# Attention in two batches of 16 key blocks in place of three of 11, 11 and 10, with the row maxima re-ordered

## The chip, the cores and the metric

The kernel runs on one core of one Trainium2 chip. The metric is the device time of one execution in microseconds (us), the lower the better. Five engines work side by side and meet only at semaphores: TensorE (PE; its weight loads are PEld), VectorE (DVE), ScalarE (ACT), GpSimd (POOL) and SyncE (SP, which here only issues DMAs).

## The reference

Two layers on a 512 x 64 x 64 map, that is 512 channels by 4096 positions:

```python
x = x + attention(group_norm(x))     # 8 heads of 64 channels, 4096 tokens
#   q, k, v = 1x1 convolutions;  AA = sum(q*q)
#   sim  = -(AA[i] + AA[j] - 2 q_i.k_j) * 64**-0.5
#   out  = softmax(sim) @ v, then a 1x1 convolution
x = x + mexican_hat_convolution_over_channels(group_norm(x))
```

Nearly all the work is the attention: 8 heads, each with 4096 x 4096 scores.

## The kernel before

**Projection.** Group norm, then v, then q and k in 32 steps (`project_tensor`): a step makes 512 columns of q and k for a pair of heads with 24 matmuls, two more for the sums of squares, and a few "early" maxima.

**Attention.** Heads go in 4 pairs, queries in 8 chunks of 512, so there are 32 tiles. A tile goes over 32 key blocks `jt` of 128 keys. For a block and a head, TensorE makes the scores with four matmuls of 64 rows by 512 columns (three of them split products for precision, the fourth adds `k_ext` x `q_ext`, the squares and the row maximum); ScalarE turns them into probabilities (`p_probs`, 16 slots: 12 in a, 4 in b); TensorE multiplies them with v (`times_v`, float32, two records a matmul, accumulated in `out_ps`). GpSimd adds up the denominators: 19 adds on the engine itself (`p_den_pool`) and 12 by DMA (`p_den_dma`) a tile. Heads 0 and 1 use the two halves of the array's rows for the scores, and the two halves of its columns for the values, and run at the same time.

**Batches.** TensorE does not alternate block by block: it makes the scores of a batch of blocks, then their values. `BATCHES` gives first block and count.

**Slots.** In a batch's score phase, each block has five slots a head: four score matmuls and one *maximum ahead*. A maximum ahead is one matmul (`L1165`) of q and k for a *later* tile, whose 128 x 512 result VectorE adds to and maximises into `run_max` (`maximum_of`, `L214`; `L213` for block 0). `MAX_SLOTS` says in which slots each head has its maximum; in the last slot both heads have one. Batches 0 and 1 take the maxima of the next tile, the last batch those of the tile after it; so the last tile has no maxima, and the last batch of the tile before has none either.

**Ring and late banks.** PSUM has 8 banks: 4 for scores (two blocks, two heads), 3 as a ring for maxima, 1 for the output. A maximum's matmul waits until VectorE has read what the bank held three uses before. The last two maxima of a batch go into score banks instead (`late_bank`), which are free once ScalarE has read them, so at the end of a score phase up to five maxima may be unread.

**Turn.** After the last maxima of a tile, VectorE transposes and reduces `run_max` and also the previous tile's denominators (`row_maxima`, `fold_denominators`) into `parts`; TensorE turns `parts` with one small matmul (`turn`, `L1202`), VectorE reads it back (`copy_maxima`, `L1350`; `read_denominators`, `L1379`), and SP stores the row as `q_ext` (`load_r`) for the next tile. VectorE's order in a tile is: maxima of batch 0, `sum_denominators` (`L1360`, `L1364`), maxima of batch 1, fold (`L1371`), row maxima (`L1337`, `L1341`), then the two reads, maxima of batch 2, `invert`. The turn stands ahead of batch 2's scores.

**Start and end.** The maxima of tile 0, and those of tile 1 that a last batch would have taken, are made in the projection's steps (`early_in`, `L657`), with the same ring of three banks. In the last tile ScalarE also rounds the output weights (`L1301`) ahead of the exponentials of `BATCHES[1][0]`. After the last values, the output projection's first chunk runs (`L992`), then the last turn, which waits for the last tile's denominators.

## Time and profile before

| | |
|---|---|
| median of 3 runs | 2624.29 us (2621.17 to 2630.67) |
| profiled execution, its own time | 2623.64 us |
| its span, first to last instruction | 2621.8 us |
| granted TensorE clock, mean | 0.996 |
| busy, of the span | PE 98%, DVE 71%, ACT 50%, POOL 74% |
| attention, tiles 0 to 30 | 336.20 to 2391.26 us |
| last tile | 2391.26 to 2458.55 us |

All times in the rows are from the profiled execution. A row of a timeline gives the start, the length, the engine, the line and the operation, `xN` the number of instructions merged into it, and in brackets the idle time before it with what ended it. Lengths of matmuls are modelled and overlap; the starts are the better measure.

### The profile page before, as it was taken

To read this page: it belongs to the slowest core of one execution; us is meant where nothing else is said; L and a number is where in the kernel's file an instruction comes from. 1 tells how busy PE (TensorE), PEld (TensorE's weight loads), DVE (VectorE), ACT (ScalarE), POOL (GpSimd) and SP (SyncE) were. 2 spreads that over 40 slices of the span, in tenths; PEclk is the share of its full clock that TensorE was granted. 3 is DMA by queue.
4 is the path that set the end of the run, shared out by engine and by line. 5 is a ranking of instruction groups with operands and counts; after the bars stand their busy time and mean duration, and the time that the engine had idled before them with its cause. 6 is when DMAs were issued, how large, how long until landed. Compare 5 with 4: busy or idle time off the path is not lost. (4 is left out here: it accounts for less than half of the span.)

```text
span 2621.8 us, 45702 instructions
## 1 busy us (share of the span) xinstructions
PE 2558.9 (98%) x16296; PEld 1688.5 (64%) x16296; DVE 1874.1 (71%) x2687; ACT 1313.6 (50%) x2428; POOL 1928.0 (74%) x1097
## 2 busy tenths in 40 slices
PE   4999999999999999999999999999999999999997
PEld 3888866666666666666666666666666666665575
DVE  6357577778777777778877777777777777782567
ACT  3344455555555555555555555555555555555313
POOL 1022468988878888988888988888889888888504
PEclk9999999999999999999999999999999999999999
DMA  5374565555567655555666555556665555555643
GB/s 187 97 219 166 197 189 109 125 117 118 117 137 175 151 121 117 117 123 119 142 167 157 122 113 124 115 118 141 164 163 121 113 119 118 114 114 121 170 162 128
DMA packets 192059, 361.10 MB, mean 138 GB/s; under 512 B 50402, under 2 KB 71584, under 8 KB 191840
## 3 DMA queue, kind: packets, MB, share of 16 engines
q0 software_dynamic: 55296, 201.35, 37.9%
q1 hardware_dynamic: 136544, 156.90, 18.3%
q8 instruction: 129, 2.11, 0.3%
q14 instruction: 90, 0.74, 0.1%
HBM read 97.48 MB, written 59.24 MB: 60 GB/s over the span
## 5 line engine op out<-in xcount | busy, mean ns | idle before, releaser
L214 DVE SCALAR_TENSOR_TENSOR p_run_max<-banks,p_aa_col,p_run_max 128x512 f32<-128x512 f32 x1984 | 1324.5, 743 | 385.9 <-PE banks L1165 345.7
L1283 ACT ACTIVATE p_probs_a<-banks 128x512 f32<-128x512 f32 x1536 | 826.7, 598 | 707.6 <-PE banks L1222 675.6
L1222 PE MATMUL banks<-p_q_hl,p_k_hl 64*128 64x512 f32 x6144 | 1156.9, 393 | 3.9 <-ACT p_probs_a L1283 3.4
L1436 POOL TENSOR_TENSOR p_den_pool<-p_den_pool,p_probs_a 128x1024 f32<-128x1024 f32 x384 | 984.6, 2564 | 23.1
L1222 PEld LDWEIGHTS banks<-p_q_hl,p_k_hl 64*128 64x128 f32 x6144 | 845.7, 184 | 141.9 <-issue 58.6
L1165 PE MATMUL banks<-p_q_max,p_k_max 64*128 64x512 f32 x1964 | 719.7, 406 | 0.8 <-DVE p_run_max L214 0.8
L1222 PE MATMUL banks<-p_q_ext,p_k_ext 64*128 64x512 f32 x2048 | 699.1, 389 | 0.0
L1232 PE MATMUL banks<-p_probs_a,p_v 128*64 128x512 f32 x3072 | 685.8, 595 | 0.0
L1436 POOL TENSOR_TENSOR p_den_pool<-p_den_pool,p_probs_b 128x1024 f32<-128x1024 f32 x192 | 498.3, 2596 | 9.2
L1232 PEld LDWEIGHTS banks<-p_probs_a,p_v 128*64 128x64 f32 x3072 | 212.1, 137 | 413.4 <-issue 394.0
L1445 POOL DMA_DIRECT2D p_den_dma<-p_probs_a x288 | 252.9, 878 | 239.8 <-ACT p_probs_a L1283 76.9
L1222 PEld LDWEIGHTS banks<-p_q_ext,p_k_ext 64*128 64x128 f32 x2048 | 367.8, 184 | 20.0
L1165 PEld LDWEIGHTS banks<-p_q_max,p_k_max 64*128 64x128 f32 x1964 | 346.4, 184 | 49.0 <-ACT p_probs_b L1283 7.6
L1283 ACT ACTIVATE p_probs_b<-banks 128x512 f32<-128x512 f32 x512 | 278.0, 596 | 17.1 <-PE banks L1222 1.9
L1232 PE MATMUL banks<-p_probs_b,p_v 128*64 128x512 f32 x1024 | 230.6, 592 | 0.0
L587 POOL TENSOR_TENSOR p_sq_lo<-p_sq,p_sq_hi 128x512 fp32r<-128x512 f32 x32 | 41.4, 1293 | 223.0 <-ACT p_sq_hi L475 222.8
L1232 PEld LDWEIGHTS banks<-p_probs_b,p_v 128*64 128x64 f32 x1024 | 73.6, 137 | 146.2 <-issue 137.0
L1290 ACT ACTIVATE p_out_raw<-banks 128x512 f32<-128x512 f32 x32 | 19.2, 599 | 253.4 <-PE banks L1232 253.4
L1360 DVE TENSOR_TENSOR p_den_sum<-p_den_dma,p_den_pool 128x1024 f32<-128x1024 f32 x32 | 77.5, 2423 | 35.1 <-DMA p_den_dma<-p_probs_b 35.1
L676 PE MATMUL banks<-p_xn_hi,p_w_hi 128*128 128x512 f32 x256 | 99.7, 389 | 0.0
L676 PE MATMUL banks<-p_xn_lo,p_w_hi 128*128 128x512 f32 x256 | 99.6, 389 | 0.0
L676 PE MATMUL banks<-p_xn_hi,p_w_lo 128*128 128x512 f32 x256 | 99.6, 389 | 0.0
(121 smaller groups left out, 1823.5 us busy)
## 6 DMA issues: line engine op xcount, KB each, us to landing
p_den_dma<-p_probs_a POOLq DMA_DIRECT2D x320, 512.0 KB, 4.4
p_den_dma<-p_probs_b POOLq DMA_DIRECT2D x64, 512.0 KB, 4.9
q_scratch<-p_qk_st SPq DMA_DIRECT2D x32, 512.0 KB, 2.7
k_scratch<-p_qk_st SPq DMA_DIRECT2D x32, 512.0 KB, 2.7
p_k_hl<-k_scratch SPq DMA_DIRECT2D x32, 512.0 KB
p_q_hl<-q_scratch SPq DMA_DIRECT2D x32, 512.0 KB, 5.1
p_half<-x_in SPq DMA_DIRECT2D x8, 1024.0 KB, 11.4
v_scratch<-p_v_st SPq DMA_DIRECT2D x32, 256.0 KB, 2.2
```

What stands on the lines that cost most here:

```text
L214: return nc.vector.scalar_tensor_tensor(out=run_max[:, h, :], in0=scored, scalar=own, in1=run_max[:, h, :], op0=ALU.add, op1=ALU.max)
L587: nc.gpsimd.tensor_tensor(sq_lo[:, :], sq[:, :], sq_hi[:, :].bitcast(F32), ALU.subtract).then_inc(sq_lo_done, 1)
L676: last = nc.tensor.matmul(acc[:, (2 * s + kind) % 4, :], (w_lo if term == 2 else w_hi)[:, m % 2, kind, c, :], (xn_lo if term == 1 else xn_ ...
L1165: return nc.tensor.matmul(out, k_max[rows, jt * P:(jt + 1) * P], q_max[rows, slot, :], start=True, stop=True)
L1222: last = nc.tensor.matmul(scores[:, jt % 2, h, :], weight, moving, start=(term == 0), stop=(term == 3))
L1232: last = nc.tensor.matmul(out_ps[h * D:(h + 1) * D, :], v_sb[:, jt, h * D:(h + 1) * D], prob(jt)[:, h, :], start=(jt == 0), stop=(jt == JT ...
L1283: nc.scalar.activation(prob(jt)[:, h, :], scores[:, jt % 2, h, :], ACT.Exp, scale=0.25).then_inc(probs_ready, 1)
L1290: nc.scalar.mul(out_raw[:, tile % 2, :], out_ps[:, :], -1.0).then_inc(out_copied, 1)
L1360: nc.vector.tensor_tensor(den_sum[:, :, :], den_dma[:, slot, :, :], den_pool[:, slot, :, :], ALU.add).then_inc(den_summed, 1)
L1436: nc.gpsimd.tensor_tensor(den_pool[:, slot, :, :], before, prob(jt), ALU.add).then_inc(pool_added, 1)
L1445: nc.gpsimd.dma_start(den_dma[:, slot, :, :], prob(jt), accum_op=ALU.add).then_inc(dma_added[slot], 16)
```

## The change

The 32 blocks go in two batches of 16. The slots of the maxima are new: head 1's maxima run one block ahead of head 0's, so that the two last maxima of a batch, which go into score banks, are both head 0's (blocks 14 and 15). VectorE takes them in that order (`TAKE_ORDER`). The turn moves from ahead of the last batch's scores into the values of batch 0, ahead of their last block. VectorE's `sum_denominators`, `fold_denominators` and `row_maxima` now follow one another after batch 0's maxima. The early maxima for tile 1 become 32 in place of 20, five a step in place of three. The names of counts (`taken_before`, `taken_early`) follow.

```diff
-BATCHES = ((0, 11), (11, 11), (22, 10))
+BATCHES = ((0, 16), (16, 16))
 LAST = len(BATCHES) - 1
+TURN_JT = BATCHES[LAST][0] - 1
-MAX_SLOTS = {11: ((4, 9, 14, 19, 25, 31, 37, 43, 48, 52), (0, 5, 10, 15, 21, 27, 33, 39, 45, 50)),
-             10: ((4, 9, 14, 19, 25, 31, 37, 42, 47), (0, 5, 10, 15, 21, 27, 33, 39, 44))}
+MAX_SLOTS = {16: ((4, 10, 16, 22, 27, 33, 39, 45, 51, 57, 63, 69, 74, 77, 78, 79),
+                  (0, 2, 7, 13, 18, 24, 30, 36, 42, 47, 53, 59, 65, 70, 76, 78))}
+TAKE_ORDER = {n: [(0, 1)] + [pair for i in range(n - 1) for pair in ((i + 1, 1), (i, 0))] + [(n - 1, 0)]
+              for n in MAX_SLOTS}
...
-                early_in[LAST_PASS + 1 + (2 * i + 1 - h) // 3].append(len(early_uses))
+                early_in[LAST_PASS + 1 + (2 * i + 1 - h) // 5].append(len(early_uses))
...
-                    uses += [("max", tile, b, i, h) for i in range(blocks - 1) for h in (1, 0)]
+                    uses += [("max", tile, b, i, h) for i, h in TAKE_ORDER[blocks][:-2]]
...
-        def late_bank(b, h):
-            return scores[:, sum(BATCHES[b]) % 2, h, :]
+        def late_bank(b, i):
+            first, blocks = BATCHES[b]
+            return scores[:, (first + blocks) % 2, i - (blocks - 2), :]
+        def late(b, i, h):
+            return h == 0 and i >= BATCHES[b][1] - 2
...
-                if i == BATCHES[b][1] - 1:
-                    wait(pe, probs_ready, 2 * (JT * tile + sum(BATCHES[b]) - 2) + h + 1)
-                    out = late_bank(b, h)
+                if late(b, i, h):
+                    which = i - (BATCHES[b][1] - 2)
+                    wait(pe, probs_ready, 2 * (JT * tile + sum(BATCHES[b]) - 2) + which + 1)
+                    out = late_bank(b, i)
...
-                    if b == LAST:
-                        turn(tile + 1)
                     scored, maxima = [0, 0], [0, 0]
                     for i in range(5 * blocks):
-                        for h in (1, 0) if i == 5 * blocks - 1 else (0, 1):
-                            if i in MAX_SLOTS[blocks][h] or i == 5 * blocks - 1:
+                        for h in (1, 0) if i >= 5 * blocks - 2 else (0, 1):
+                            if i in MAX_SLOTS[blocks][h]:
...
                     for jt in range(first, first + blocks):
+                        if jt == TURN_JT:
+                            turn(tile + 1)
                         times_v(tile, jt)
...
             def maxima(tile, b):
                 later, first = taken_in(b)
-                for i in range(BATCHES[b][1]):
-                    for h in (1, 0):
-                        count = taken(tile, b, i, h)
-                        wait(dve, max_ready, count)
-                        if first + i == 0:
-                            wait(dve, max_turned, tile + later)
-                        else:
-                            wait(dve, max_read, count - 2)
+                for i, h in TAKE_ORDER[BATCHES[b][1]]:
+                    wait(dve, max_ready, taken(tile, b, i, h))
+                    if first + i == 0:
+                        wait(dve, max_turned, tile + later)
+                    else:
+                        wait(dve, max_read, taken(tile, b, i - 1, h) if i else taken_before(tile, b))
```

## Rows read from the trace of the kernel before

**Rows 1.** Stretch of tiles 0 to 30: length, busy us (instructions) by engine, clock, DMA.

```profile
336.20:2391.26 2055.06, 2054.24 (x13930) 1297.92 (x13930) 1556.51 (x2209) 1090.61 (x2016) 1763.05 (x988) 1.00 0.58 130
```

**Rows 2.** Waits over the span: who, for whom, us in total, times, longest.

```profile
ACT p_probs_a L1283 <- PE banks L1222: 675.6, 155, 10.2
...
DVE p_run_max L214 <- PE banks L1165: 345.7, 122, 7.8
```

**Rows 3.** Timeline of TensorE in one tile: where phases begin.

```profile
1222.03 0.49 PE L1222 MATMUL banks<-p_q_hl,p_k_hl 64*128 64x512 f32 x1
...
1235.13 1.08 PE L1232 MATMUL banks<-p_probs_a,p_v 128*64 128x512 f32 x4
...
1244.62 0.38 PE L1202 MATMUL banks<-p_neg_ident,p_parts 128*64 128x128 f32 x2
1244.93 0.50 PE L1222 MATMUL banks<-p_q_hl,p_k_hl 64*128 64x512 f32 x1
...
1256.88 5.37 PE L1232 MATMUL banks<-p_probs_a,p_v 128*64 128x512 f32 x24
...
1265.61 0.50 PE L1222 MATMUL banks<-p_q_hl,p_k_hl 64*128 64x512 f32 x1
```

**Rows 4.** Timeline of VectorE in the same tile.

```profile
1214.62 5.23 DVE L1360 TENSOR_TENSOR p_den_sum<-p_den_dma,p_den_pool 128x1024 f32<-128x1024 f32 x1
...
1222.57 0.75 DVE L214 SCALAR_TENSOR_TENSOR p_run_max<-banks,p_aa_col,p_run_max 128x512 f32<-128x512 f32 x1 [1.44 <-PE banks L1165]
1223.49 13.92 DVE L214 SCALAR_TENSOR_TENSOR p_run_max<-banks,p_aa_col,p_run_max 128x512 f32<-128x512 f32 x21 [0.17 <-PE banks L1165]
1237.32 1.21 DVE L1371 TENSOR_REDUCE p_parts<-p_run_turned 128x32 f32<-128x1024 f32 x1
1238.67 1.25 DVE L1337 STREAM_TRANSPOSE p_run_turned<-p_run_max 128x1024 f32<-128x1024 f32 x1
1239.95 1.22 DVE L1341 TENSOR_REDUCE p_parts<-p_run_turned 128x32 f32<-128x1024 f32 x1
```

**Rows 5.** Timeline of TensorE: last maxima of batch 1's score phase.

```profile
1234.17 0.50 PE L1165 MATMUL banks<-p_q_max,p_k_max 64*128 64x512 f32 x1
...
1234.74 0.45 PE L1165 MATMUL banks<-p_q_max,p_k_max 64*128 64x512 f32 x2
```

**Rows 6.** Line L1360: ns minimum/median/maximum over the 32 tiles.

```profile
L1360 DVE TENSOR_TENSOR p_den_sum<-p_den_dma,p_den_pool x32: 1211/2043/5232, 419.3 to 2472.2; 128x1024 f32<-128x1024 f32 x32
```

**Rows 7.** Timeline of ScalarE in the last tile, where no maxima run.

```profile
2392.49 11.44 ACT L1283 ACTIVATE p_probs_a<-banks 128x512 f32<-128x512 f32 x22 [0.51 <-PE banks L1222]
2412.26 1.23 ACT L1301 CAST p_w_hi<-p_w_raw 128x512 fp32r<-128x512 f32 x2 [8.32 <-DMA p_w_raw<-wo_t]
```

**Rows 8.** Timeline of TensorE: first matmuls of two adjacent projection steps with three maxima.

```profile
302.46 0.39 PE L676 MATMUL banks<-p_xn_hi,p_w_hi 128*128 128x512 f32 x1
...
309.04 0.39 PE L676 MATMUL banks<-p_xn_hi,p_w_hi 128*128 128x512 f32 x1
```

**Rows 9.** Timeline of VectorE: an early maximum in the projection.

```profile
295.86 0.75 DVE L213 TENSOR_SCALAR p_run_max<-banks,p_aa_col 128x512 f32<-128x512 f32 x1 [0.43 <-PE banks L657]
```

**Rows 10.** Timeline of TensorE: phases of the last tile, and the last turn.

```profile
2391.26 0.50 PE L1222 MATMUL banks<-p_q_hl,p_k_hl 64*128 64x512 f32 x2
...
2402.97 9.66 PE L1232 MATMUL banks<-p_probs_a,p_v 128*64 128x512 f32 x44
2412.56 0.73 PE L1222 MATMUL banks<-p_q_hl,p_k_hl 64*128 64x512 f32 x4
...
2429.28 1.08 PE L1232 MATMUL banks<-p_probs_a,p_v 128*64 128x512 f32 x4
...
2438.77 0.38 PE L1202 MATMUL banks<-p_neg_ident,p_parts 128*64 128x128 f32 x2
...
2449.82 5.37 PE L1232 MATMUL banks<-p_probs_a,p_v 128*64 128x512 f32 x24
...
2476.06 0.69 PE L1202 MATMUL banks<-p_neg_ident,p_parts 128*64 128x128 f32 x2 [5.31 <-DVE p_parts L1371]
```

More of the change, by code:

```diff
@@ L198, in taken, with taken_before, taken_early @@
         def taken(tile, b, i, h):
-            return UNITS * tile + 2 * (BATCHES[b][0] + i) + 2 * BATCHES[LAST][1] + 1 - h + 1
+            return taken_before(tile, b) + TAKE_ORDER[BATCHES[b][1]].index((i, h)) + 1
+        def taken_before(tile, b):
+            return UNITS * tile + 2 * BATCHES[b][0] + 2 * BATCHES[LAST][1]
+        def taken_early(i, h):
+            return 2 * i + 1 - h + 1
         def taken_for(tile, jt):
-            return UNITS * (tile - 1) + 2 * (jt + 1)
+            for b, (_, blocks) in enumerate(BATCHES):
+                later, first = taken_in(b)
+                if first <= jt < first + blocks:
+                    return taken(tile - later, b, jt - first, 0)
         def taking(tile, b):
@@ L518, in take @@
                         i, h = which
-                        count = taken(-1, LAST, i, h)
+                        count = taken_early(i, h)
                         dve.wait_ge(max_ready, count)
@@ L643, in give @@
                         elif before == "next":
-                            pe.wait_ge(max_read, taken(-1, LAST, *of))
+                            pe.wait_ge(max_read, taken_early(*of))
                         else:
@@ L1063, in program @@
                 if taking(tile, b):
-                    uses += [("max", tile, b, i, h) for i in range(blocks - 1) for h in (1, 0)]
+                    uses += [("max", tile, b, i, h) for i, h in TAKE_ORDER[blocks][:-2]]
         uses.append(("turn", TILES + 1))
         place = {use: index for index, use in enumerate(uses)}
-        place["turn", TILES + 1] += 2
+        place["turn", TILES + 1] += (RING - 1 - len(uses) + 1) % RING
         def ring_bank(*use):
             return ring[:, place[use] % RING, :]
-        def late_bank(b, h):
-            return scores[:, sum(BATCHES[b]) % 2, h, :]
+        def late_bank(b, i):
[3 more added lines that the diff above has]
+            return h == 0 and i >= BATCHES[b][1] - 2
         @block.sync
@@ L1170, in bank_free @@
                 if place[use] < RING:
-                    wait(pe, max_read, taken(-1, LAST, BATCHES[LAST][1] - 1, 0))
+                    wait(pe, max_read, taken_early(BATCHES[LAST][1] - 1, 0))
                     return
@@ L1214, in score @@
                     if taking(*before):
-                        wait(pe, max_read, taken(*before, BATCHES[before[1]][1] - 1, h))
+                        wait(pe, max_read, taken(*before, BATCHES[before[1]][1] - 2 + h, 0))
                 if term == 3 and jt == 0:
@@ L1319, in maxima @@
                 later, first = taken_in(b)
-                for i in range(BATCHES[b][1]):
-                    for h in (1, 0):
-                        count = taken(tile, b, i, h)
-                        wait(dve, max_ready, count)
-                        if first + i == 0:
-                            wait(dve, max_turned, tile + later)
-                        else:
-                            wait(dve, max_read, count - 2)
-                        late = i == BATCHES[b][1] - 1
-                        scored = late_bank(b, h) if late else ring_bank("max", tile, b, i, h)
-                        maximum_of(first + i, h, scored).then_inc(max_read, 1)
+                for i, h in TAKE_ORDER[BATCHES[b][1]]:
[4 more added lines that the diff above has]
+                        wait(dve, max_read, taken(tile, b, i - 1, h) if i else taken_before(tile, b))
+                    scored = late_bank(b, i) if late(b, i, h) else ring_bank("max", tile, b, i, h)
+                    maximum_of(first + i, h, scored).then_inc(max_read, 1)
             def row_maxima(tile):
```

## The prediction

> **What bounds the kernel now.** I read the stretches first. In tiles 0 to 30 TensorE is busy for 2054.2 of 2055.1 us, VectorE for 1556.5 and GpSimd for 1763.1 [rows 1]. That is 66.29 us a tile, set by TensorE's order of work; but "busy" says little here, because the lengths of matmuls are modelled and overlap. So I went on to the waits: VectorE waits for TensorE 346 us in all, at most 7.8 us at once, and ScalarE for TensorE 676 us [rows 2]. Both wait mainly in the value phases, when TensorE makes nothing for them. What counts is who is late *inside* a score phase, and for this I took the timeline of one tile and measured phases from start to start.
>
> Batch 1's scores run from 1222.03 to 1235.13 (13.10 us), its values to 1244.62 (9.49), the turn takes 0.31, batch 2's scores go from 1244.93 to 1256.88 (11.95) and its values to 1265.61 (8.73) [rows 3]. A value phase of 11 without a turn behind it takes 9.59 [rows 10], batch 0's phases being like these: 2 x 13.10 + 11.95 + 9.59 + 9.49 + 0.31 + 8.73 = 66.27, which agrees with 66.29.
>
> The pace of a full stream is 29 matmuls in 6.58 us, 0.227 us each [rows 8]. A score phase of 11 blocks has 55 slots, 12.48 us; it takes 13.10. VectorE shows why: it starts its first maximum 0.54 us into the phase, the second at 1.46, and then 21 run without a gap in 13.92 us, one per (13.92 - 0.74) / 20 = 0.659 us [rows 4]. It needs 2 x 0.659 = 1.32 us a block where TensorE needs 5 x 0.227 = 1.13. The phase survives this because five results may be unread at its end. The check: the 20th maximum (slot 52) reuses the bank of VectorE's 17th, which ends at 1.46 + 15 x 0.659 + 0.74 = 12.09 us. TensorE's row stands at 12.14, and is 0.50 long, not 0.39, for its weights came late [rows 5]. From it to the first value are 0.96 us. So VectorE already sets the last slots of a score phase, by a small amount.
>
> **The change, part by part.**
>
> *Score phases, the main term.* A phase of 16 needs 80 slots, 18.14 us at TensorE's pace. VectorE has 32 maxima. Its second, (1, head 1), follows the first on the same head, so it waits for it: 0.54 + 0.75 + 0.14, the 0.14 from the gap between the fold's end at 1238.53 and the next dependent start at 1238.67 [rows 4]. It starts at 1.43. The last maximum that uses the ring, (15, head 1) in slot 78, is the 30th and needs the 27th read, which ends at 1.43 + 25 x 0.659 + 0.74 = 18.65. TensorE then starts it at 18.70; one slot is left, so the values start 0.96 - 0.23 = 0.73 later: **19.4 us**. The bounds: 18.34 if VectorE were never late (18.14 and 0.2 for the ends), 13.10 + 5 x 1.32 = 19.7 if each added block cost VectorE's full pace. Two phases are 38.8 us against 38.15: **+0.65 a tile**. Put generally, three phases let VectorE leave 15 of a tile's 64 maxima to the value phases, two phases leave it 10, and the freed time of one phase change does not pay for five maxima.
>
> *Value phases.* A block costs 9.59 - 8.73 = 0.86, so 16 take 9.59 + 5 x 0.86 = 13.89. The turn's net price is 9.49 + 0.31 - 9.59 = 0.21, and I keep it in its new place, where the tile shape of the array does not change around it [rows 3, 10]. 2 x 13.89 + 0.21 = 27.99 against 28.12: **-0.13**.
>
> *The turn's wait.* VectorE ends the 32nd maximum near 22.1 us. Then come the sum (1.2 to 5.2 us, median 2.0 [rows 6]) and transpose, fold, transpose, reduce, 1.25 + 1.21 + 1.25 + 1.22 with about 0.3 in gaps [rows 4]: 27.3 plus the sum. The turn is due after 15 value blocks, at 19.4 + 13.0 = 32.4. Only a sum over 5.0 us is late, and by 0.2 us: nothing. Below nothing it cannot be. Behind the waiting turn would stand one value block and all of batch 1. The two reads after it (0.3 us each) end before slot 4, which reuses the turn's bank.
>
> *Sum of a tile.* +0.65 - 0.13 = +0.52; tiles 0 to 29 have all their maxima: 30 x 0.52 = **+15.6**. With 19.3 and 19.6 for the phase this is +10 and +28.
>
> *Projection.* Twelve more early maxima: 12 x 0.227 = 2.7. Six steps now give four of them in one burst at the step's end. The fourth needs the first's bank: VectorE starts 0.43 after the matmul and takes 0.75 [rows 9], so it starts about 1.33 after the first, where 0.68 would be free. 6 x 0.65 = 3.9. **+6.6** (2.7 if the burst is hidden, 8 if VectorE has other work there).
>
> *Tile 30.* Its last batch has no maxima. Such a phase is 10.74 for 10 blocks (from 2438.77 + 0.31 to 2449.82) [rows 10]; ScalarE then sets the pace, 22 exponentials in 11.44 us, so 2 x (11.44 - 0.60) / 21 = 1.03 a block at most [rows 7]; 16 blocks take 16.7. 19.4 + 16.7 against 2 x 13.10 + 10.74, and -0.13: **-1.0**.
>
> *Tile 31.* No maxima at all. Its score phases were 11.71, 16.72 and 10.74 [rows 10]. The second waited for ScalarE, which had waited 8.3 us for the output weights [rows 7]. Now these copies stand ahead of block 16, whose scores start 13.9 us after the last exponential of batch 0, and are covered. 16.6 + 16.7 against 39.17, and -0.13: **-6.0**.
>
> *The end.* The last turn waited 5.31 us for the last denominators [rows 10]. TensorE now has 13.9 us of values, not 8.7, behind its last scores, while GpSimd's lag to the last scores stays: the wait goes, and the values cover the first output loads. **-6** (-3 to -7).
>
> *GpSimd and SP* lie off the path: a block's slot is needed again a whole half tile later (33 us), while GpSimd does a block in 1763.1 / (31 x 32) = 1.78 us [rows 1], 28.4 for 16. No queue on SP gets a wait that comes later than now: k_max for a new pair is free earlier.
>
> Sum: 15.6 + 6.6 - 1.0 - 6.0 - 6.0 = +9.2 on the profiled execution's 2623.64 us, that is 2632.8. It stands 0.65 us under the median of the runs: **2633 us**, 0.3% up.
>
> **A page's rule.** Score and value phases use different tile shapes, 64*128 and 128*64 [rows 3]. The Trainium skill says in "TensorEngine Tiling (Array Packing)", Key Properties, that a change of tiling mode drains TensorE; by that rule one round trip less is a gain, and it is the first rival. The same page, PSUM Bottleneck, says that tiling speeds up TensorE but not the evacuation of PSUM; by that rule the trace's 1.32 against 1.13 us a block is what decides, and the change costs time.
>
> **The rivals.**
>
> *Switches win (faster).* Take the cost of a phase pair as a line through the two sizes shown: 13.10 + 9.59 for 11, 11.95 + 8.73 for 10, so 2.01 a block and 0.58 fixed. Two pairs save 0.58 a tile: 30 x -0.58 + 6.6 - 1 - 6 - 6 = -24, 2600 us. It holds if the score phase comes at 18.85; from 19.15 on a tile gains nothing. Against it: the line runs through two phases in which VectorE is only just late, and its 1.32 us a block has nowhere to go but the phase's end. 0.08.
>
> *The turn stalls (slower).* If VectorE's five tasks slow each other or the sum often takes 5 us or more, the turn waits; each us is paid 31 times. With 1 us, 2664. For it: 5.23 in one tile shown [rows 4]; against it: the median. 0.10.
>
> *ScalarE sets the pace (slower).* The new slots give a block's four scores 4.8 slots, 1.10 us, between maxima, and ScalarE takes 1.03 [rows 7]. Its lateness would have to exceed the room that VectorE leaves (1 us a phase). With 0.3 us more a phase: 2651. 0.08.
>
> *Nothing moves,* tail and tiles alike: 2624. 0.06.
>
> *The forecast,* own range 2622 to 2645: 0.68, of which 0.17 lies above 2637.
>
> **The numbers.** A difference under 0.5% (13 us) is about what a measurement of this kernel cannot tell from none. Faster: 0.08. Slower, over 2637: 0.10 + 0.08 + 0.17 = 0.35. Same: 0.57. The range that leaves out 2 in 10 is 2615 to 2650.
>
> **What the profile after would show.** Score phases of tiles 1 to 29 near 19.4 us with the maxima of slots 77 and 78 late behind VectorE, which runs 0.659 us apart to the end; 18.9 speaks for the first rival. Value phases near 13.9, the turn without idle time. Six projection steps near 7.7 us. The last tile near 61 us, and the last turn's wait of 5.31 us gone or small. I am wrong if the phase is under 19.15 or over 19.6, for every 0.1 us there is 6 us.

## The result and the profile after

The changed kernel takes **2639.13 us** (median of 4 runs, 2638.29 to 2644.78) beside 2622.91 of the kernel before (4 runs, 2621.17 to 2630.67): a ratio of 1.0059 by the comparison of runs, with a 95% interval of 1.0046 to 1.0071. It is slower, by 0.6%. The span of the profiled execution grew from 2621.8 to 2636.5 us, 14.7 us, and the mean granted clock hardly moved (0.996 and 0.995).

**The page.** Engine, busy us, share of the span and number of instructions. No engine lost busy time to speak of; the change moves work and changes no amount of it.

```profile
span 2636.5 us, 45620 instructions
PE 2557.8 (97%) x16296; PEld 1740.5 (66%) x16296; DVE 1870.4 (71%) x2687; ACT 1332.6 (51%) x2428; POOL 1930.7 (73%) x1097
```

**The stretches of the kernel after.** First the attention of tiles 0 to 30, from the first score to the start of tile 31, and then tile 31; the columns are the length and each engine's busy time, the granted clock, the DMA share and GB/s.

```profile
341.65:2406.52 2064.87, 2053.14 (x13919) 1351.15 (x13919) 1544.27 (x2198) 1110.98 (x2017) 1763.74 (x988) 1.00 0.58 130
2406.52:2467.12 60.60, 60.60 (x388) 33.12 (x386) 18.19 (x13) 37.27 (x73) 48.16 (x27) 1.00 0.66 161
```

Against [rows 1] the first stretch starts 5.45 us later (341.65 for 336.20) and is 9.81 us longer (2064.87 for 2055.06). Tile 31 is 60.60 long, where it was 67.29 (2391.26 to 2458.55). The whole attention is then 2125.47 for 2122.35, +3.1. From the last value to the end of the span are 2636.5 - 2467.12 = 169.4 us; before, 2621.8 - 2458.55 = 163.25: +6.1. The account: 5.45 + 3.1 + 6.1 = 14.7, all of the difference.

**One half tile of the kernel after, TensorE's timeline** (start, us from start to end, what, and in brackets the idle time before it with what ended it). Batch 0, whose values now hold the turn.

```profile
1210.14 0.50 PE L1245 MATMUL banks<-p_q_hl,p_k_hl 64*128 64x512 f32 x1
...
1227.76 0.89 PE L1187 MATMUL banks<-p_q_max,p_k_max 64*128 64x512 f32 x2
1228.16 0.50 PE L1245 MATMUL banks<-p_q_hl,p_k_hl 64*128 64x512 f32 x1
...
1228.81 0.50 PE L1187 MATMUL banks<-p_q_max,p_k_max 64*128 64x512 f32 x2 [0.16 <-DVE p_run_max L231]
1229.15 0.39 PE L1245 MATMUL banks<-p_q_ext,p_k_ext 64*128 64x512 f32 x1
...
1229.47 10.52 PE L1255 MATMUL banks<-p_probs_a,p_v 128*64 128x512 f32 x48
...
1242.40 0.27 PE L1225 MATMUL banks<-p_neg_ident,p_parts 128*64 128x128 f32 x1
...
1243.57 0.49 PE L1245 MATMUL banks<-p_q_hl,p_k_hl 64*128 64x512 f32 x1
```

The scores take 1229.47 - 1210.14 = **19.33 us**; the last maxima, in slots 77 and 78, start late, and the last one's row names VectorE as what it waited for. No row of batch 1 in [rows 3, 5] does; over the whole span such waits are listed below. Of the 61 score phases with maxima 60 are 19.31 to 19.34 long. The values with the turn take 14.10, those of batch 1 13.88. A tile is (2342.91 - 410.61) / 29 = 66.63 us on the mean of tiles 1 to 29; the same figure of before is 66.28.

**VectorE's timeline of the same half tile** answers to [rows 4].

```profile
1210.69 21.55 DVE L231 SCALAR_TENSOR_TENSOR p_run_max<-banks,p_aa_col,p_run_max 128x512 f32<-128x512 f32 x32 [11.29 <-PE banks L1187]
1232.16 3.41 DVE L1381 TENSOR_TENSOR p_den_sum<-p_den_dma,p_den_pool 128x1024 f32<-128x1024 f32 x1
...
1239.52 1.22 DVE L1362 TENSOR_REDUCE p_parts<-p_run_turned 128x32 f32<-128x1024 f32 x1
1242.82 0.28 DVE L1371 TENSOR_REDUCE p_r_row<-banks 32x32 fp32r<-32x128 f32 x1 [2.08 <-PE banks L1225]
```

All 32 maxima run in one unbroken group, one every (21.55 - 0.74) / 31 = 0.67 us, and it ends 2.8 us after the first value started. The row maxima are ready at 1240.74 and the turn starts at 1242.40: it has 1.7 us to spare and waits for nothing.

**The waits of the kernel after** (total us, times, longest), beside [rows 2]. VectorE waits for TensorE less often and longer at once; between phases it is idle as before.

```profile
ACT p_probs_a L1306 <- PE banks L1245: 477.1, 64, 14.6
...
DVE p_run_max L231 <- PE banks L1187: 338.9, 30, 11.7
...
PEld banks L1187 <- DVE p_run_max L231: 57.5, 124, 1.7
```

The last row says that the weight loads of the maxima wait for VectorE 124 times, about twice in each of the 61 phases with maxima. In the kernel before the same wait came twice in all:

```profile
PEld banks L1165 <- DVE p_run_max L214: 1.5, 2, 1.2
```

**A burst of the projection after.** Three early maxima and the fourth, which waits for VectorE to give back the first one's bank. Such a step takes 7.69 to 7.75 us; one with three early maxima took 6.57 [rows 8].

```profile
309.94 0.84 PE L674 MATMUL banks<-p_q_pad,p_k_max 128*128 128x512 f32 x3
311.17 0.50 PE L674 MATMUL banks<-p_q_pad,p_k_max 128*128 128x512 f32 x1 [0.39 <-DVE p_run_max L231]
```

**The end of the kernel after: TensorE, GpSimd, VectorE.** The last scores, the first output matmul (where the last value ends), and the last turn, which answers to the last row of [rows 10]; then GpSimd's last DMA additions of denominators, and VectorE's sum of them.

```profile
2452.92 0.39 PE L1245 MATMUL banks<-p_q_ext,p_k_ext 64*128 64x512 f32 x1
...
2467.12 0.50 PE L1009 MATMUL banks<-p_o_hi,p_w_hi 128*128 128x512 f32 x1
...
2490.74 0.69 PE L1225 MATMUL banks<-p_neg_ident,p_parts 128*64 128x128 f32 x2 [12.42 <-DVE p_parts L1392]
```

```profile
2456.81 0.88 POOL L1466 DMA_DIRECT2D p_den_dma<-p_probs_a  x1 [0.31 <-POOL p_den_pool L1457]
...
2468.48 0.88 POOL L1466 DMA_DIRECT2D p_den_dma<-p_probs_a  x1 [8.40 <-DMA p_den_dma<-p_probs_a]
...
2482.51 0.88 POOL L1466 DMA_DIRECT2D p_den_dma<-p_probs_b  x1
```

```profile
2486.92 1.23 DVE L1381 TENSOR_TENSOR p_den_sum<-p_den_dma,p_den_pool 128x1024 f32<-128x1024 f32 x1 [11.18 <-DMA p_den_dma<-p_probs_b]
```

TensorE stands idle for 12.42 us ahead of the last turn, where it stood for 5.31. The turn comes 37.8 us after the last scores (2452.92 to 2490.74); before, 26.6 (2449.5 to 2476.06). Counted from the start of tile 31, the last scores come 46.40 us on, where they came 58.24 us on before; the turn comes 84.22 us on, where it came 84.80. So the turn hardly moved while TensorE's work ahead of it became 11.8 us shorter. From the turn to the end of the span both take 145.75 us.

### The profile page after: what moved, and what is told of

Its sections match the earlier page's. It is cut to its first block, busy times and chain, and to the rows that moved or that the text cites. A ratio compares the mean times of both kernels' runs of the same rounds, so it can differ in the third digit from the quotient of the medians.

```text
span 2636.5 us, 45620 instructions
## 1 busy us (share of the span) xinstructions
PE 2557.8 (97%) x16296; PEld 1740.5 (66%) x16296; DVE 1870.4 (71%) x2687; ACT 1332.6 (51%) x2428; POOL 1930.7 (73%) x1097
## 3 DMA queue, kind: packets, MB, share of 16 engines
q1 hardware_dynamic: 136544, 156.90, 17.9%
## 4 chain that ended last, share of the span: by engine, by line
PE 54%; issue 30%; DVE 12%; DMA 2%; POOL 1%; SPq 1%; ACT 0%; DVEq 0%; POOLq 0%; ACTq 0%
PE banks L1255 33%; DVE p_run_max L231 11%; PE banks L693 7%; PE banks L646 3%; PE banks L1245 3%; PE banks L1009 3%; PE banks L1187 1%; DVE p_run_max L230 1%; PE banks L1030 1%; PE banks L674 1%; DMA p_den_dma<-p_probs_a 1%; PE banks L1039 1%; DMA p_half<-x_in 1%; POOL p_den_pool L1457 0%; DMA p_den_dma<-p_probs_b 0%
## 5 line engine op out<-in xcount | busy, mean ns | idle before, releaser
L1306 ACT ACTIVATE p_probs_a<-banks 128x512 f32<-128x512 f32 x1536 | 837.1, 600 | 490.7 <-PE banks L1245 477.1
L1245 PEld LDWEIGHTS banks<-p_q_hl,p_k_hl 64*128 64x128 f32 x6144 | 860.0, 184 | 90.1 <-issue 53.0
L1245 PE MATMUL banks<-p_q_ext,p_k_ext 64*128 64x512 f32 x2048 | 788.6, 389 | 0.0
L1187 PE MATMUL banks<-p_q_max,p_k_max 64*128 64x512 f32 x1952 | 743.4, 404 | 11.7 <-DVE p_run_max L231 10.8
L1255 PE MATMUL banks<-p_probs_a,p_v 128*64 128x512 f32 x3072 | 673.3, 594 | 0.0
L1245 PEld LDWEIGHTS banks<-p_q_ext,p_k_ext 64*128 64x128 f32 x2048 | 376.7, 184 | 9.8
L1306 ACT ACTIVATE p_probs_b<-banks 128x512 f32<-128x512 f32 x512 | 291.5, 601 | 57.2 <-PE banks L1245 54.7
L1255 PE MATMUL banks<-p_probs_b,p_v 128*64 128x512 f32 x1024 | 237.4, 594 | 0.0
L1381 DVE TENSOR_TENSOR p_den_sum<-p_den_dma,p_den_pool 128x1024 f32<-128x1024 f32 x32 | 69.4, 2169 | 47.8 <-DMA p_den_dma<-p_probs_b 47.8
## 6 DMA issues: line engine op xcount, KB each, us to landing
p_half<-x_in SPq DMA_DIRECT2D x8, 1024.0 KB, 11.4
```

The lines of the kernel that those rows point to most:

```text
L1187: return nc.tensor.matmul(out, k_max[rows, jt * P:(jt + 1) * P], q_max[rows, slot, :], start=True, stop=True)
L1245: last = nc.tensor.matmul(scores[:, jt % 2, h, :], weight, moving, start=(term == 0), stop=(term == 3))
L1255: last = nc.tensor.matmul(out_ps[h * D:(h + 1) * D, :], v_sb[:, jt, h * D:(h + 1) * D], prob(jt)[:, h, :], start=(jt == 0), stop=(jt == JT ...
L1306: nc.scalar.activation(prob(jt)[:, h, :], scores[:, jt % 2, h, :], ACT.Exp, scale=0.25).then_inc(probs_ready, 1)
L1381: nc.vector.tensor_tensor(den_sum[:, :, :], den_dma[:, slot, :, :], den_pool[:, slot, :, :], ALU.add).then_inc(den_summed, 1)
```

## The experiments

The kernel before was run again beside each group of experiments, and that median is given with each result. "One run" is a single run with its profile, and is used for its trace alone. Phases are measured from the start of the first score to the start of the first value.

**1. Half of each maximum, in the kernel after.** The theory is that VectorE's 0.66 us a maximum sets the 19.33; the rival, that 80 slots cost this much anyway. All maxima but the first block's cover 256 of 512 queries, so the kernel leaves out half of them; TensorE's work is untouched.

```
-            return nc.vector.scalar_tensor_tensor(out=run_max[:, h, :], in0=scored, scalar=own,
-                                                  in1=run_max[:, h, :], op0=ALU.add, op1=ALU.max)
+            return nc.vector.scalar_tensor_tensor(out=run_max[:, h, 0:CH // 2], in0=scored[:, 0:CH // 2], scalar=own,
+                                                  in1=run_max[:, h, 0:CH // 2], op0=ALU.add, op1=ALU.max)
```

> The changed kernel with every maximum after block 0 taken over the first 256 of the 512 queries only (it leaves the other half out), so that VectorE has about 0.4 us a maximum instead of 0.66. If VectorE's pace sets the score phase of 16 (19.33 us in the changed kernel), the phase falls to TensorE's own pace, 18.3 to 18.6 us, and the whole to about 2636 - 61 x 0.9 = 2582 us. If ScalarE or TensorE itself sets it, the phase stays at 19.2 to 19.4.

One run: 2622.78 us beside 2624.39. TensorE's timeline, first score and first value of a half tile:

```profile
1191.56 0.50 PE L1245 MATMUL banks<-p_q_hl,p_k_hl 64*128 64x512 f32 x1
...
1210.11 0.65 PE L1255 MATMUL banks<-p_probs_a,p_v 128*64 128x512 f32 x2
```

The phase is 18.55 us (18.55 to 18.62 where nothing else waits), 0.75 less: VectorE's pace does set it. But the kernel gained some 16 us, not the 61 x 0.75 = 46 of the phases. Phases next to a change of head pair grew, most of them to between 20.6 and 23.1 us, some 25 us in all. The waits name one of which the kernel after has only 0.5 us, ScalarE for the DMA additions of denominators that still read the buffer it wants to write:

```profile
ACT p_probs_a L1306 <- DMA p_den_dma<-p_probs_a: 40.3, 11, 14.6
```

The last turn came 42.8 us after the last scores. So a faster TensorE runs into the denominators, in the middle and at the end.

**2. The same in the kernel before.** The prediction held that VectorE also set the last slots of a phase of 11.

```
-            return nc.vector.scalar_tensor_tensor(out=run_max[:, h, :], in0=scored, scalar=own,
+            return nc.vector.scalar_tensor_tensor(out=run_max[:, h, 0:CH // 2], in0=scored[:, 0:CH // 2], scalar=own,
...
```

> The same half-width maxima in the kernel before. If VectorE is only just late in a phase of 11, the phase of 11 falls from 13.10 to about 12.7 and that of 10 from 11.95 to about 11.6, 1.1 us a tile and 2588 us in all. Against the changed kernel with half maxima this gives what one phase change costs when VectorE is out of the way: by the straight line of the prediction 0.58 us a tile, by the ends that I counted 0.2 to 0.3. If VectorE were no limit here, nothing moves.

One run: 2619.8 us beside 2624.39.

```profile
1219.29 0.49 PE L1222 MATMUL banks<-p_q_hl,p_k_hl 64*128 64x512 f32 x1
...
1232.34 0.65 PE L1232 MATMUL banks<-p_probs_a,p_v 128*64 128x512 f32 x2
```

13.05 for 13.10, and 11.88 for 11.95. A VectorE that is hardly ever late gives back 0.05 us: it does not hold the phase of 11. Experiments 1 and 2 together compare two batches with three, VectorE made fast in both: 2 x 18.56 + 27.98 = 65.10 us a tile in two, 2 x 13.05 + 11.88 + 28.12 = 66.10 in three. The new division is worth **1.0 us a tile** without VectorE; the kernel after pays it back, and 0.35 more, through VectorE. This 1.0 is not the price of the phase change alone, since the tables of slots differ as well: experiments 5 and 7 part the two.

**3. The sizes alone.** The kernel before with two batches of 16 and slots of 16 by its own rule: the second head's maxima are not one block ahead, and the turn stays at the end of the values. What 16/16 costs is told apart from the other two parts.

```
-BATCHES = ((0, 11), (11, 11), (22, 10))
+BATCHES = ((0, 16), (16, 16))
-MAX_SLOTS = {11: ((4, 9, 14, 19, 25, 31, 37, 43, 48, 52), (0, 5, 10, 15, 21, 27, 33, 39, 45, 50)),
...
+MAX_SLOTS = {16: ((4, 9, 14, 19, 25, 31, 37, 43, 49, 54, 60, 66, 71, 75, 78),
+                  (0, 5, 10, 15, 21, 27, 33, 39, 45, 51, 56, 62, 68, 73, 77))}
...
-                early_in[LAST_PASS + 1 + (2 * i + 1 - h) // 3].append(len(early_uses))
+                early_in[LAST_PASS + 1 + (2 * i + 1 - h) // 5].append(len(early_uses))
...
-        place["turn", TILES + 1] += 2
+        place["turn", TILES + 1] += (RING - 1 - len(uses) + 1) % RING
```

> The kernel before with the batches 16 and 16 alone: both heads' maxima in the old order, the two last ones of both heads in score banks, the turn ahead of the second batch's scores, five early maxima a step. If the sizes and VectorE's pace decide, the score phase is 19.3 to 19.5 us and the whole within 5 us of the changed kernel (2635 to 2645). If the new order of the heads or the moved turn matters, it differs: over 19.7 us a phase if the order was what made 16 possible, and a stall at the turn if the place was.

2649.04 us (2647.65 to 2655.99) beside 2624.39, ratio 1.0099 [1.0081, 1.0116]. Phases are 19.39 to 19.41, values 13.88 and, with the turn behind them, 13.78 + 0.31 = 14.09. So the whole of the tile's loss is in the sizes, as the first alternative had it; the turn costs the same at the end of the values as inside them (14.09 and 14.10); the order one block ahead is worth 0.06 us a phase. The whole is 10 us above the changed kernel, where at most 5 were expected. Phases without maxima are 17.15 here and 16.3 in the kernel after (three of them, 2.5 us), one phase stalled at 22.29 (2.9), and the 0.07 us of 60 phases are 4. The last turn came 37.2 us after the last scores: the loss at the end belongs to the sizes as well.

**4. The last tile's DMA additions left out, in the kernel after.** The six from block 16 on are dropped, so the last denominators lack them.

```
-                wait(dve, dma_added[slot], 16 * len(DMA_JTS) * (tile // 2 + 1))
+                wait(dve, dma_added[slot], 16 * (len(DMA_JTS) * (tile // 2 + 1) - (len(DMA_JTS) // 2 if tile == TILES - 1 else 0)))
...
+                if tile == TILES - 1 and jt >= PSLOTS:
+                    return
```

> The changed kernel without the last tile's six denominator additions by DMA from block 16 on (left out of the sum). If the last turn waits because GpSimd's chain of such DMAs lies further behind the last scores and meets the output loads, the wait before the last turn (from 2479 to 2490.7) falls under 1 us and the time by 10 to 12 us, to about 2625. If the wait is that of the output projection's first chunk or of its loads, it stays.

One run: 2630.27 us beside 2624.39. TensorE's timeline of the end:

```profile
2482.45 0.39 PE L1009 MATMUL banks<-p_o_hi,p_w_lo 128*128 128x512 f32 x1
...
2484.23 0.43 PE L1225 MATMUL banks<-p_neg_ident,p_parts 128*64 128x128 f32 x2 [1.39 <-DVE p_parts L1392]
```

The idle time ahead of the turn falls from 12.42 to 1.39, and the turn comes 26.8 us after the last scores instead of 37.8: the 11 us are GpSimd's chain of denominators. The whole gained less, since one phase at a change of head pair took 22.64 us in this execution (ScalarE waited 32.8 us for DMA additions in all).

**5. Other slots, in the kernel before.** Left open by 2: what holds a phase of 11 at 13.10 when 55 slots are 12.48? The rival to VectorE is ScalarE, whose four exponentials of a block the old slots bunch; these slots space them. Only the table changes.

```
-MAX_SLOTS = {11: ((4, 9, 14, 19, 25, 31, 37, 43, 48, 52), (0, 5, 10, 15, 21, 27, 33, 39, 45, 50)),
-             10: ((4, 9, 14, 19, 25, 31, 37, 42, 47), (0, 5, 10, 15, 21, 27, 33, 39, 44))}
+MAX_SLOTS = {11: ((2, 8, 14, 19, 24, 30, 38, 43, 48, 53), (0, 3, 9, 15, 20, 28, 33, 39, 44, 50)),
+             10: ((1, 8, 14, 19, 25, 32, 38, 43, 48), (0, 5, 10, 15, 20, 28, 32, 38, 44))}
```

> The kernel before with other slots for the maxima and nothing else: head 0 in 2, 8, 14, 19, 24, 30, 38, 43, 48, 53 and head 1 in 0, 3, 9, 15, 20, 28, 33, 39, 44, 50 (11 blocks), and likewise for 10. Half-width maxima left the phase of 11 at 13.06 us, so VectorE is not what keeps it 0.4 us above TensorE's pace. If it is head 1's scores, which stand one slot behind head 0's and need ScalarE's second exponential of two blocks before, then slots that leave head 1 more room bring it to about 12.9 and that of 10 to 11.6: 0.7 a tile, about 2602 us. If it is a fixed cost at the ends of a phase, nothing moves (2624).

**2616.24 us** (2614.28 to 2621.77, 10 runs) beside 2624.78, ratio 0.9972 [0.9962, 0.9981]: a small gain, clear of the runs' spread, and the shortest median of all these kernels, though 14 us short of the 2602 expected.

```profile
1217.10 0.49 PE L1222 MATMUL banks<-p_q_hl,p_k_hl 64*128 64x512 f32 x1
...
1229.99 0.65 PE L1232 MATMUL banks<-p_probs_a,p_v 128*64 128x512 f32 x2
```

The phase of 11 is 12.89 here, 12.92 as a rule: the 0.18 us lay in the order of slots. That it was room for ScalarE fits the waits of TensorE's weight loads for the exponentials, first in the kernel before, then here:

```profile
PEld banks L1222 <- ACT p_probs_a L1283: 23.0, 84, 3.9
```

```profile
PEld banks L1222 <- ACT p_probs_a L1283: 8.7, 21, 4.7
```

The phase of 10 stayed at 11.95 where 11.6 was expected; a second table for 10 (experiment 11) left it there too, and its cause stays open.

**6. The projection's burst cut in two, in the kernel after.** Two early maxima at either place of a step instead of one and four.

```
-            return early_in[s][:1] if kind == 0 else early_in[s][1:]
+            cut = 2 if s > LAST_PASS else 1
+            return early_in[s][:cut] if kind == 0 else early_in[s][cut:]
```

> The changed kernel with the five early maxima of a projection step given as two and three in place of one and four. If the burst of four on three banks costs 0.65 us a step, steps 25 to 30 fall from 7.7 to 7.03 us and attention starts 3.9 us earlier (337.8 for 341.65). If what those steps lose is VectorE's other work, they stay near 7.7.

One run: 2637.34 us beside 2624.78. The bursts run without a gap:

```profile
310.18 0.84 PE L675 MATMUL banks<-p_q_pad,p_k_max 128*128 128x512 f32 x3
310.86 0.39 PE L694 MATMUL banks<-p_xn_hi,p_w_hi 128*128 128x512 f32 x1
```

The stretch from the projection's own turn to the first score is 64.11 us for 68.27: 4.2 less, where the prediction gave the burst 3.9. The first score phase gave 1.45 back (23.12 for 21.67); part of that is the granted TensorE clock, 0.93 over this phase and 1.00 in the kernel after.

**7. Four batches of 8.** The other direction: one phase change more, and a VectorE that should never be late.

```
-BATCHES = ((0, 11), (11, 11), (22, 10))
+BATCHES = ((0, 8), (8, 8), (16, 8), (24, 8))
...
+MAX_SLOTS = {8: ((4, 10, 14, 19, 28, 33, 38), (1, 6, 11, 17, 23, 28, 34))}
...
-        place["turn", TILES + 1] += 2
+        place["turn", TILES + 1] += (RING - 1 - len(uses) + 1) % RING
```

> The kernel before with four batches of 8, the other way from the change. If five unread maxima a phase are what matters, a phase of 8 (16 maxima, 11 of them to be read before the last bank is free) is never held by VectorE and takes about 9.5 us, value phases 7.0: 38.0 + 28.25 = 66.25 a tile, the same as before, 2615 to 2630 us. If what a phase change costs decides (0.58 a tile by the line), it is 0.6 x 32 = 19 us slower, 2643.

2630.12 us (2627.46 to 2634.79, 10 runs) beside 2624.78, ratio 1.0022 [1.0012, 1.0031].

```profile
1202.64 0.50 PE L1221 MATMUL banks<-p_q_hl,p_k_hl 64*128 64x512 f32 x2
...
1212.12 0.65 PE L1231 MATMUL banks<-p_probs_a,p_v 128*64 128x512 f32 x2
```

A phase of 8 is 9.48 us, 40 slots being 9.07, and a tile 66.21, the same as in three batches (66.27). The loss is not in such tiles but in three phases at changes of head pair (14.46, 11.4 and 11.74) and in the last tile (72.72 for 67.29). With this the three divisions stand at 66.21, 66.28 and 66.63 us a tile.

Now the phase change can be priced. From four batches here (66.21) to two with VectorE made fast (65.10, experiment 1) two changes go: (66.21 - 65.10) / 2 = **0.55 us a change**, close to the 0.58 of the prediction's line. Half way between them three batches would take 65.66. Experiment 2 has 66.10; the slots of experiment 5 would give back 2 x 0.18 = 0.36 of these 0.45 us. So of the 1.0 us of experiments 1 and 2 about half is the change of phases, and most of the rest the better order of the slots. This is an estimate across kernels: if any of the 66.21 is VectorE's, the price is lower still, and no run has three batches with both the new slots and half-width maxima.

**8. The output weights later, in the kernel before.** The copies that held up the last tile's second batch go to the third.

```
-                    if tile == TILES - 1 and jt == BATCHES[1][0]:
+                    if tile == TILES - 1 and jt == BATCHES[LAST][0]:
```

> The kernel before with ScalarE's copies of the output weights ahead of block 22 in place of block 11. The wait in the last tile goes (its second score phase 16.7 to about 11, -5.5 us). If the end is held by GpSimd's chain of denominators, the last turn waits that much longer and the time stays at 2621 to 2625; if the gain is TensorE's, it is 2618.

One run: 2625.57 us beside 2624.78. The last tile's phases become 11.72, 11.68 and 10.71, which is 5 us less than 11.71, 16.72 and 10.74. And all of it goes at the turn:

```profile
2476.57 0.47 PE L1202 MATMUL banks<-p_neg_ident,p_parts 128*64 128x128 f32 x1 [10.43 <-DVE p_parts L1371]
```

It stands at 2476.57 (2476.06 before), with 10.43 us idle instead of 5.31. This is the 5 us of the forecast for tile 31 made alone: in the kernel before too it is worth nothing in this run. From the start of tile 31 the turn is 85.75 us on, beside 84.80.

**9 to 11. The tail's additions on VectorE.** If GpSimd is what ends last, its last six additions by DMA can go to VectorE, which has little to do in the last tile (18.19 of 60.60 us busy in the kernel after). Tried in the kernel after with the split burst (9), in the kernel before (10), and in the kernel before with new slots and late weights (11). The core of the edit, beside which GpSimd leaves these additions out as in experiment 4; 11 also has the table of experiment 5 for phases of 11, and another for 10:

```
+TAIL_JTS = [j for j in DMA_JTS if j >= PSLOTS]
...
+            def add_tail(k, jt):
+                tile, slot = TILES - 1, (TILES - 1) % 2
+                wait(dve, probs_ready, 2 * (JT * tile + jt + 1))
+                if k == 0:
+                    wait(dve, dma_added[slot], 16 * (len(DMA_JTS) * (tile // 2 + 1) - TAIL))
+                wait(dve, tail_added, k)
+                nc.vector.tensor_tensor(den_dma[:, slot, :, :], den_dma[:, slot, :, :], prob(jt),
+                                        ALU.add).then_inc(tail_added, 1)
...
+             10: ((2, 9, 14, 21, 27, 33, 38, 43, 48), (0, 2, 10, 15, 23, 29, 33, 39, 45))}
```

> The changed kernel with its two side costs mended: the early maxima of a step given as two and three, and the last tile's six denominator additions by DMA from block 16 on made by VectorE. If the change's loss is VectorE's pace in the score phases (0.36 us a tile, 11 us) plus the end (12 us from GpSimd's chain) plus the projection, then this takes back the end and 3 us of the projection: the last turn follows the output projection's first chunk at once, about 2624 us, level with the kernel before. If the end is held by something else (the output loads), it stays at 2634 to 2638.

> The kernel before with the same six additions on VectorE. Its last turn waits 5.3 us; if this is GpSimd's chain, the wait goes and 3 to 5 us with it, 2617 to 2620 us; the adds may hold the output projection's first chunk by up to 2 us. If not, 2622 to 2625.

> The kernel before, three batches kept, with all that the runs pointed to: other slots (head 0 and head 1 apart; for the batch of 10 in 2, 9, 14, 21, 27, 33, 38, 43, 48 and 0, 2, 10, 15, 23, 29, 33, 39, 45), the output weights' copies ahead of block 22, the six additions on VectorE. Phases of 11 at 12.9 and of 10 at 11.75 give 0.55 a tile, 17 us; the last tile 6; the end 5: about 2596 to 2600 us. If the shorter tiles run into GpSimd's chain, the gain stops near 2610.

| run | us (runs' range) | before | ratio, 95% interval | last turn |
|---|---|---|---|---|
| 9, after | 2633.33 (2631.66 to 2636.27) | 2625.62 | 1.0029 [1.0016, 1.0042] | 2487.28 |
| 10, before | 2622.93 (2621.65 to 2629.31) | 2625.62 | 0.9994 [0.9982, 1.0005] | 2475.73 |
| 11, before, all three | 2619.32 (2611.81 to 2628.09) | 2625.62 | 0.9976 [0.9963, 0.9989] | 2473.75 |

None of the three reaches the gain that was expected, and 10 is not told apart from the kernel before; its forecast for the case that the wait does not go (2622 to 2625) is what came. VectorE's timeline of 9 shows why:

```profile
2446.55 16.69 DVE L1445 TENSOR_TENSOR p_den_dma<-p_den_dma,p_probs_a 128x1024 f32<-128x1024 f32 x5
...
2466.46 12.45 DVE L893 TENSOR_TENSOR p_o_lo<-p_o_raw,p_o_hi 128x512 fp32r<-128x512 f32 x8
2478.84 1.21 DVE L1388 TENSOR_TENSOR p_den_sum<-p_den_dma,p_den_pool 128x1024 f32<-128x1024 f32 x1
```

Beside GpSimd's additions one of VectorE's takes 16.69 / 5 = 3.3 us, and the same form takes 1.21 at 2478.84. The output's splits (L893) are queued behind them, and TensorE waits for them:

```profile
2469.45 0.47 PE L1014 MATMUL banks<-p_o_hi,p_w_hi 128*128 128x512 f32 x1 [3.80 <-DVE p_o_lo L893]
```

The 48 output matmuls ahead of the turn take 17.9 us (2469.45 to 2487.35), where they took 11.2 in the kernel after. Behind that idle time the granted clock was lower too: 0.52 from 2469.45 to 2479.80, that is near the lower of its two levels (1.2 and 2.4 GHz), and 1.00 in the kernel after's chunk. The turn no longer waits for the denominators but for the output chunk: a new wait in the old one's place.

**12. The input's last loads held back,** in the kernel before with the slots of 5 and late weights: if the additions are slow because the loads of the output's phase share the DMA engines, they are fast without them. The edit holds back 2 MB of these loads; those of `p_o_raw` start as before.

```
+            wait(sp, dma_added[(TILES - 1) % 2], 16 * len(DMA_JTS) * TILES // 2)
```

> The kernel before with three batches, the other slots for the maxima (phases of 11 at 12.92), the output weights' copies ahead of block 22, and SP's two loads of the residual input held until the last tile's denominator additions by DMA have landed. At the end of the kernel before, these additions took 8.6 and 9.7 us to land beside 4 MB of output loads. If the loads are what slows them, they land in 5 to 7 us and the last turn comes near 2455 to 2460, about 2605 us in all. If GpSimd's chain is simply that far behind the last scores, the turn stays 22 us and more behind them and the time at 2610 to 2616.

2617.6 us (2608.9 to 2636.12, 12 runs) beside 2625.39, ratio 0.9971 [0.9953, 0.999], not told apart from experiment 5. The first addition behind the last scores still took 7.48 us, beside the `p_o_raw` loads; the last three landed in 4.4 to 4.9, where the last two of the kernel before took 9.65 and 8.56. Yet the turn stands at 2474.05, 29.9 us after the last scores. Counted from the start of tile 31 it is 82.57 us on, beside 85.75 in experiment 8, which has the same late weights and the old slots: 3 us sooner. Two things remain. GpSimd's own backlog ends with an addition issued at 2465.30 and landed 4.46 us later; and VectorE is busy with the output's splits until 0.5 us after that:

```profile
2453.14 17.18 DVE L873 TENSOR_TENSOR p_o_lo<-p_o_raw,p_o_hi 128x512 fp32r<-128x512 f32 x6 [3.34 <-ACT p_o_hi L837]
2470.24 1.21 DVE L1361 TENSOR_TENSOR p_den_sum<-p_den_dma,p_den_pool 128x1024 f32<-128x1024 f32 x1
```

So a shorter backlog alone would not have brought this turn forward. One phase at a change of head pair took 21.09 us (granted clock 0.90), and ScalarE's timeline names the DMA additions again:

```profile
1408.60 2.06 ACT L1284 ACTIVATE p_probs_a<-banks 128x512 f32<-128x512 f32 x4 [4.73 <-DMA p_den_dma<-p_probs_a]
```

## Why the prediction came out as it did, point by point

**Score phases: right.** 19.4 was forecast and 19.33 measured, 0.07 too much; experiment 1 shows that VectorE's pace is what holds it. The steps are right too: the 27th read ends 18.62 us into the phase (18.65 forecast), and the last maximum on the ring starts at 18.67 (18.70). From there to the first value it is 0.66 and not 0.73, and this is the miss. Two of these 0.07 a tile are all of the difference between the forecast +0.52 a tile and the measured +0.35 (38.66 - 38.15 = +0.51 for the scores, -0.14 for the values, and 0.02 of rounding). Over tiles 0 to 29 the term came to 11.3 us (1.2 for tile 0, 10.1 for the others), not 15.6.

**The reading of the phase of 11: wrong, without harm.** That VectorE already set its last slots is refuted by experiment 2 (0.05 us) and by 5 (0.18 from the slots alone; what they made room for was ScalarE, as far as the waits tell). The 0.96 us from the late maximum to the first value was taken from a row that VectorE had not made late; it was good enough to give 19.4.

**Values and turn: right.** 13.88 for 13.89; the turn's price is 14.10 - 13.88 = 0.22 for 0.21; its inputs stood ready 1.7 us early. Experiment 3 shows that its place costs nothing either way.

**Projection: right.** +6.42 for +6.6, the six steps near 7.7 us, and the burst 4.2 of it by experiment 6. Attention started 5.45 later, as the projection's own turn came 1 us sooner in that execution.

**Tile 30 and tile 31: right.** -1.5 for -1.0, and -6.7 for -6.0, the weights' copies being covered as worked out.

**The end: wrong, and in sign.** This is the step that failed: that GpSimd's lag to the last scores stays. The prediction said "GpSimd's lag to the last scores stays: the wait goes", and gave -6; the runs gave +6.1. The lag did not stay: it went from 26.6 us to 37.8. In a tile without maxima TensorE and ScalarE make a block in 16.3 / 16 = 1.0 us, while GpSimd needs 1.78 [rows 1]. Where the last tile gets shorter, by 6.7 us here and by 5 in experiment 8, GpSimd gets no faster, and the turn stays about where GpSimd's chain puts it: 84.22 us behind the start of tile 31, beside 84.80 before and 85.75 in experiment 8. So tile 31's gain was real on TensorE and worth nothing for the span, since something else ended last. The view that told it was at hand, the wait of 5.31 us ahead of the last turn [rows 10]: TensorE already waited there, so nothing that TensorE gained ahead of it could count. Experiment 4 shows the chain (11 us go with the additions), and 8 shows the same in the kernel before. The DMA is a part of the chain's length, though not of its growth: in the kernel after, two additions took 11.13 and 7.79 us to land beside the output's loads, and the last, behind them, 4.39,

```profile
2456.81 11.13 DMA p_den_dma<-p_probs_a
...
2468.48 7.79 DMA p_den_dma<-p_probs_a
...
2482.51 4.39 DMA p_den_dma<-p_probs_b
```

(these are rows of its chain); in the kernel before the last two took 9.65 and 8.56. In experiment 12 faster additions bring the turn forward by some 3 us, and VectorE's splits then stand beside them.

**GpSimd and SP off the path: too strong.** It holds for tiles 0 to 29 of the kernel after, whose waits name no such thing. But 1.78 x 32 = 57 of 66.6 us is a narrow margin, and at the changes of head pair it is used up by little: in the phases of 20 to 23 us in experiments 1, 3, 4 and 12 ScalarE waits for these additions.

**The sum.** +9.2 was forecast and 14.7 came in the profiled execution. The tiles were put 4.3 us too high, tile 30, tile 31 and the projection (by its start) 2.4 too high together, and the end 12.1 too low: 9.2 - 4.3 - 2.4 + 12.1 = 14.6. The direction came out of the terms that were right; that the total stands this near owes something to errors of both signs. The median of 2639.13 lies in the forecast's own range of 2622 to 2645, but in the part above 2637: with its line at 2637 the prediction had given "slower" 0.35 and "same" 0.57.

**The rivals.** "Switches win" had the price of a change about right (0.58 forecast, 0.55 by experiments 1 and 7) and still lost, although the new slots were worth nearly as much again. Its condition was a phase of 18.85 us: experiment 1, with VectorE out of the way, has 18.55, but the changed kernel has 19.33, above the 19.15 at which a tile gains nothing. The Trainium skill states in "TensorEngine Tiling (Array Packing)", Key Properties, that a change of tiling mode drains TensorE. The trace agrees so far as a round trip has a fixed cost, 0.55 us with the start and end of both phases; what of it is the drain no run separates. The same page of the Trainium skill, PSUM Bottleneck, says that tiling speeds up TensorE but not the reading of PSUM; here the trace agrees (1.32 us a block for VectorE beside 1.13 for TensorE), and this decides. The turn never stalled, ScalarE did not set the pace of the changed kernel's phases with maxima, and "nothing moves" is excluded by the interval.

## What to carry to other kernels

A longer phase leaves the same number of results unread at its end, so the slower reader's pace is paid for every block above it: compare reader and maker per block (1.32 and 1.13 us here) before crediting a saved change of phases. Before crediting a gain near the end, look for the engine that the last step waits for: TensorE was already idle there, so what it gained ahead of that step turned into idle time. And an engine that is "off the path" at 57 of 66 us is a limit just ahead: in four of these kernels a phase at a change of head pair waited for its additions. A difference between two kernels is the price of one thing only if nothing else differs: the 1.0 us here was a change of phases and a table of slots.

## What the runs showed of the hardware

VectorE's addition of 128x1024 in SBUF takes 1.21 us alone and 3.3 beside GpSimd's additions of the same form (experiment 9), whose own mean is 2.58 us in the kernel after. An addition by DMA of 512 KB lands in 4.5 to 5.0 us in the median of the kernel after, and in 7.8 to 11.1 beside the output's loads; with 2 MB of these loads held back it took 7.5 beside the rest and 4.4 to 4.9 behind them (experiment 12). A change between the two tile shapes of the array and back, with the start and end of both phases, came to about 0.55 us (an estimate from experiments 1 and 7). After 3.80 us of idle time on TensorE and further pauses the granted clock was 0.52 over the next 10.35 us (experiment 9).
